# Two dense mixture-of-experts stages: expert columns dealt across the tiles, one gate spread per token group

**Profile.** How to read it: one execution, slowest core, us unless ns; L and a number is a source line. 1 busy time by engine, 2 the same in 40 slices (tenths; PEclk the granted TensorE clock), 3 DMA queues, 4 the chain that set the end, 5 groups by cost and what they waited for, 6 DMA issues and landing times. The chain is left out here.

```text
span 1880.7 us, 51323 instructions
## 1 busy us (share of the span) xinstructions
PE 1508.9 (80%) x17752; PEld 1015.1 (54%) x17783; DVE 1216.7 (65%) x2844; ACT 1166.5 (62%) x2291; POOL 922.1 (49%) x894
## 2 busy tenths in 40 slices
PE   3698996699985989659928999999955599954886
PEld 2365664344432666434416888888832366643664
DVE  4476774677774778566756777777645577857332
ACT  3266676455543999657756777777652499962342
POOL 3366776122223988613344444444421388964553
PEclk7799997799995999679959999999977599966999
DMA  5222210000003322010000000000001423231110
GB/s 169 79 65 56 67 47 1 6 1 0 0 7 94 95 81 73 2 45 0 0 5 2 3 3 3 3 3 3 3 6 49 138 81 89 64 91 31 41 51 16
DMA packets 73007, 73.95 MB, mean 39 GB/s; under 512 B 9984, under 2 KB 66278, under 8 KB 72560
## 3 DMA queue, kind: packets, MB, share of 16 engines
q1 hardware_dynamic: 69696, 65.06, 12.0%
q0 software_dynamic: 3120, 6.30, 1.2%
HBM read 40.79 MB, written 25.62 MB: 35 GB/s over the span
## 5 line engine op out<-in xcount | busy, mean ns | idle before, releaser
L1214 POOL TENSOR_TENSOR work<-work 128x512 f16<-128x512 f32 x384 | 435.1, 1159 | 152.9 <-ACT work L1052 138.2
L1126 DVE TENSOR_REDUCE work<-bank 128x4 f16<-128x512 f32 x384 | 257.9, 691 | 66.4 <-PE bank L971 64.1
L1051 ACT ACTIVATE work<-bank 128x512 f16<-128x512 f32 x384 | 243.6, 634 | 86.9 <-PE bank L983 80.3
L1052 ACT ACTIVATE work<-bank 128x512 f32<-128x512 f32 x384 | 244.8, 637 | 0.0
L786 POOL TENSOR_TENSOR work<-work 128x512 f16<-128x512 f32 x128 | 147.6, 1158 | 177.6 <-ACT work L653 176.5
L1601 POOL TENSOR_TENSOR work<-work 128x512 f16<-128x512 f32 x72 | 83.3, 1157 | 263.2 <-ACT work L1595 263.2
L1534 PE MATMUL bank<-xnT,stacks 128*128 (+1 forms) x744 | 202.6, 384 | 8.2 <-DVE work L1613 4.9
L971 PE MATMUL bank<-stacks 128*128 128x512 f16 x384 | 150.8, 395 | 31.0 <-DMA stacks<-in_k_rows 21.3
L1587 ACT ACTIVATE work<-bank 128x512 f32<-128x512 f32 x160 | 95.3, 597 | 109.3 <-PE bank L1534 109.0
L998 PE MATMUL bank<-stacks,work 128*128 128x9 f16 x1536 | 152.7, 168 | 8.3 <-POOL work L1214 6.4
L983 PE MATMUL bank<-work,stacks 128*128 128x128 f16 x1536 | 151.7, 222 | 0.5
(11 more groups left out here) (283 smaller groups left out, 3945.4 us busy)
## 6 DMA issues: line engine op xcount, KB each, us to landing
heads<-work SPq DMA_DIRECT2D x144, 128.0 KB, 2.4
stacks<-heads SPq DMA_DIRECT2D x192, 96.0 KB
work<-ctxT SPq DMA_DIRECT2D x24, 256.0 KB, 3.6
X<-in_x SPq DMA_DIRECT2D x4, 512.0 KB, 6.9
stacks<-in_ctx SPq DMA_DIRECT2D x4, 512.0 KB, 6.3
W_ffn<-in_F_up SPq DMA_DIRECT2D x1, 2048.0 KB, 7.5
W_ffn<-in_F_down SPq DMA_DIRECT2D x1, 2048.0 KB, 11.7
rows<-X SPq DMA_DIRECT2D x1, 2048.0 KB, 9.3
```

The source lines that it names most:

```text
L1051: act.activation(Phi[:, quad, :], ps[:], ACT.Exp, scale=scale)
L1052: act.activation(P32[:, quad, :], ps[:], ACT.Exp, scale=scale).then_inc(s["exp_done"], 1)
L1126: dve.tensor_reduce(dst, PS[quad % 2][:].rearrange("p (h k) -> p h k", h=4), AX, ALU.max).then_inc(s["max_done"], 1)
L1214: pool.tensor_tensor(Plo[:, quad, :], P32[:, quad, :], Phi[:, quad, :], ALU.subtract).then_inc(s["plo_pool"], 1)
```

**Timings so far.**

- time, median of 3 runs (range): 1882.71 us (1881.04 to 1883.44)
- the profiled execution: its own time / span of its trace: 1882.64 us / 1880.7 us
- mean granted TensorE clock, share of full speed: 0.885

**Computes.**

```python
# layer 0: 8 experts, top 2, hidden 176 each: 1408 hidden columns = 11 tiles of 128
h = silu(x @ w1[e]) * (x @ w3[e]);   y = sum_e gate[e] * (h @ w2[e])
# layer 1: 16 routed experts of 64 (top 4), and 2 shared ones of 64 without a gate: 1152 columns = 9 tiles
h = gelu(x @ up[e]);                 y = sum_shared h @ down[e] + sum_e gate[e] * (h @ down[e])
```

**Change tried.** The hidden columns are dealt to the tiles so that row p of every gated tile belongs to the same expert: tile t of layer 0 takes the columns 11p + t, a gated tile of layer 1 the columns 8p + t - 1 of the routed ones. So gate_sel has one block instead of 11 or 8, and one gate matmul per group of 512 tokens serves all its tiles, in a PSUM bank that alternates by group. The up weights are not moved: TensorE loads their halves with a stride of 11 or 8 elements. The rows of the down weights are dealt out while they are loaded: a list of small DMAs (9 in layer 1) put behind the attention's own on SyncE's queue, with a semaphore of its own, which ScalarE waits for in the router. Besides, the low half goes to VectorE in 3 tiles of a group instead of 6 (layer 0) or 5 (layer 1), the others to GpSimd, and the loop over groups is unrolled.

```diff
-    c["gate_sel0"] = gate_rows(8, [[((128 * t + r) // 176, r) for r in range(128)] for t in range(11)], 11,
-                               HID_SCALE / (W_SCALE * X_SCALE))
-    c["gate_sel1"] = gate_rows(16, [[(2 * t + r // 64, r) for r in range(128)] for t in range(8)], 8, HID_SCALE)
+    c["gate_sel0"] = gate_rows(8, [[(r // 16, r) for r in range(128)]], 1, HID_SCALE / (W_SCALE * X_SCALE))
+    c["gate_sel1"] = gate_rows(16, [[(r // 8, r) for r in range(128)]], 1, HID_SCALE)
...
+    down_loaded = [sem(f"down_loaded{l}") for l in range(2)]
     EXPERTS = {0: 8, 1: 16, 3: 8}
     TOP = {0: 2, 1: 4, 3: 1}
     TILES = {0: 11, 1: 9, 3: 32}
+    def mixed_rows(l, down):
+
+        dst = down.rearrange("p (t d) -> p t d", d=D)
+        if l == 1:
+            loads = [(dst[:, 0, :], A["F1_down"][:, 0:D])]
+            for b in range(8):
+                loads.append((dst[16 * b:16 * b + 16, 1:9, :], A["F1_down"][:, D * (b + 1):D * (b + 2)].rearrange("(p t) d -> p t d", t=8)))
+            return loads
+        loads = []
+        for b in range(11):
+            src = A["F0_down"][:, D * b:D * b + D]
+            r, end = 128 * b, 128 * b + 128
+            while r < end:
+                p, t = divmod(r, 11)
+                if t == 0 and end - r >= 11:
+                    many = (end - r) // 11
+                    rows = src[r - 128 * b:r - 128 * b + 11 * many, :].rearrange("(p t) d -> p t d", t=11)
+                    loads.append((dst[p:p + many, :, :], rows))
+                    r += 11 * many
+                else:
+                    some = min(11 - t, end - r)
+                    loads.append((dst[p:p + 1, t:t + some, :], src[r - 128 * b:r - 128 * b + some, :].unsqueeze(0)))
+                    r += some
+        return loads
+    def columns_of(l, half, t):
+
+        if l == 0:
+            return half.rearrange("p (c t) -> p t c", t=11)[:, t, :]
+        return half[:, D:].rearrange("p (c t) -> p t c", t=8)[:, t - 1, :] if t else half[:, 0:D]
...
-        loads = [(w[k], A[f"F{l}_{k}"]) for k in w]
+        loads = [(w[k], A[f"F{l}_{k}"]) for k in w if l == 3 or k != "down"]
...
+    def down_load_phase(l):
+        def sync(sp):
+            for dst, src in mixed_rows(l, ffn_weights(l)[0]["down"]):
+                sp.dma_start(dst, src).then_inc(down_loaded[l], 16)
+        return dict(sync=sync)
...
+            act.wait_ge(down_loaded[l], 16 * len(mixed_rows(l, w["down"])))
             for i in range(2):
                 some = slice(i * TILES[l] * 64, (i + 1) * TILES[l] * 64)
                 act.activation(w["down"][:, some], w["down"][:, some], ACT.Copy, scale=W_SCALE).then_inc(scaled, 1)
...
-        lo_on_dve = [t % 2 == 0 for t in range(n)]
+        lo_on_dve = [t % (4 if l == 0 else 3) == 0 for t in range(n)]
-        def gate_of(t):
-
-            return {0: t, 1: t - 1 if t else None, 3: t // 4}[l]
-
-        def gate_bank(t):
-            return PS[4 + ((t // 4) % 2 if l == 3 else t % 2)]
+        def gated(t):
+        def gate_bank(g):
+            return PS[4 + g % 2]
...
         def ok(g):
-            return not isinstance(g, int) or 0 <= g < NG4
+            return 0 <= g < NG4
 
         def rounds(eng, group):
-            group(0)
-            if NG4 > 1:
-                with eng.Fori(1, NG4) as g:
-                    group(g)
-            group(NG4)
+            for g in range(NG4 + 1):
+                group(g)
...
                     if ok(g):
                         tok = bass.ds(g * 512, 512)
                         N = g * n + t
-                        gt = gate_of(t)
                         if l == 0:
                             wait(pe, prod_done, N - before(t, 2) + 1)
-                            product(PS[2 + t % 2][:], lambda x: halves["up2"][:, x, 128 * t:128 * t + 128], lambda y: x16[:, y, tok])
-                        if gt is not None and (l != 3 or t % 4 == 0):
-                            wait(pe, hid_done, N - 4 if l == 3 else N - before(t, 2) + 1)
-                            pe.matmul(gate_bank(t)[:], gate_sel[:, 128 * gt:128 * gt + 128], gateT[:, tok], start=True, stop=True)
+                            product(PS[2 + t % 2][:], lambda x: columns_of(l, halves["up2"][:, x, :], t), lambda y: x16[:, y, tok])
+                        if t == 0:
+                            wait(pe, hid_done, (g - 1) * n)
+                            pe.matmul(gate_bank(g)[:], gate_sel[:, 0:128], gateT[:, tok], start=True, stop=True)
                         wait(pe, act_done, N - before(t, UB) + 1)
-                        product(PS[t % UB][:], lambda x: halves["up"][:, x, 128 * t:128 * t + 128],
+                        product(PS[t % UB][:], lambda x: columns_of(l, halves["up"][:, x, :], t),
                                 lambda y: x16[:, y, tok]).then_inc(up_ready, 1)
                     if late and not first:
                         down(*late)
...
@@ -1617,10 +1649,10 @@
                         prev = behind(g, t, before(t, 3))
                         if prev:
                             dve.wait_ge(lo_dve if lo_on_dve[prev[1]] else lo_pool, low_count(*prev))
-                        if gate_of(t) is None:
+                        if not gated(t):
                             last = dve.tensor_scalar(hid[:, t % 3, :], src, HID_SCALE, None, ALU.mult)
                         else:
-                            last = dve.tensor_tensor(hid[:, t % 3, :], src, gate_bank(t)[:], ALU.mult)
+                            last = dve.tensor_tensor(hid[:, t % 3, :], src, gate_bank(g)[:], ALU.mult)
                         last.then_inc(hid_done, 1)
                     late = behind(g, t, 1)
                     if late and lo_on_dve[late[1]]:
@@ -2216,6 +2248,8 @@
             else:
                 phases.append(merge(layer_norm(), first))
             phases.append(wide_attention(l) if l == 2 else narrow_attention(l))
+            if l < 2:
+                phases[-1] = merge(phases[-1], down_load_phase(l))
             ran.append("att")
         else:
             norm = layer_norm(halves=(l != 2), rows=(l == 3))
```

More of the change, by code:

```diff
@@ L1502, in before @@
             return m if t >= m else t + n - max(x for x in range(n) if x % m == t)
-        def gate_of(t):
-            return {0: t, 1: t - 1 if t else None, 3: t // 4}[l]
-        def gate_bank(t):
-            return PS[4 + ((t // 4) % 2 if l == 3 else t % 2)]
+        def gated(t):
+            return l == 0 or t > 0
+        def gate_bank(g):
+            return PS[4 + g % 2]
         def low_count(g, t):
@@ L1540, in down @@
                     wait(pe, y_stored, g)
-                    if l == 3:
-                        for p in range(3):
-                            pe.matmul(PS[6][:], b2_part[:, p, :], gateT[:, bass.ds(g * 512, 512)], start=(p == 0), stop=False)
                 product(PS[6][:], lambda x: halves["down"][:, x, 128 * t:128 * t + 128], lambda y: hid16[:, t % NH, y, :],
-                        start=(t == 0 and l != 3), stop=(t == n - 1)).then_inc(down_done, 1)
+                        start=(t == 0), stop=(t == n - 1)).then_inc(down_done, 1)
             def group(g):
@@ L1586, in group @@
                         wait(act, prod_done if l == 0 else hid_done, N - before(t, 3) + 1)
-                        act.activation(act_out[:, t % 3, :], PS[t % UB][:], func, scale=1.0 / (W_SCALE * X_SCALE),
-                                       **(dict(bias=w["b1"][:, t:t + 1]) if l == 3 else {})).then_inc(act_done, 1)
+                        act.activation(act_out[:, t % 3, :], PS[t % UB][:], func, scale=1.0 / (W_SCALE * X_SCALE)).then_inc(act_done, 1)
                     late = behind(g, t, 1)
```

**After the run.**

| | before | after |
|---|---|---|
| median (range) | 1883.08 us (1881.04 to 1883.58) | 1852.04 us (1850.84 to 1853.01) |
| the profiled execution / its span | 1882.64 / 1880.7 us | 1850.84 / 1848.8 us |
| mean granted TensorE clock | 0.885 | 0.885 |

A forecast was written before the change was run, and what follows sets the result against it. TensorE was taken to bound both expert stages. 29 us from fewer matmuls, plus 2 for the gate's wait, minus 2 for y's wait and low halves, gave 29 us: 1882.7 to 1854 us, range 1847 to 1864 us.

The forecast's parts named there:

- The main cause: Both expert stages: 136 fewer gate matmuls (80 in layer 0, 56 in layer 1) on TensorE, 29 us gained.
- the distance between matmuls: TensorE in the expert stages: about 0.216 us between matmul starts, from 25 us over 112 with idle time off.
- a longer wait for the stored y in layer 1: TensorE's wait, 2.2 us in 90, lengthens as a gate matmul that filled it goes; 2 us off, with GpSimd's share.
- GpSimd's low halves: Expert stages: GpSimd's share of the low halves adds some latency; charged within the 2 us taken off with y's wait.
- Unrolling changes little: Loop over groups in the expert stages: unrolling it was expected to change little, with no term in the sum.
- The gate's wait: Layer 0, head of a group: gate matmul no longer waits for the previous tile's hidden values, up to 2 us gained.
- ScalarE did not take over in layer 1: Layer 1: ScalarE comes close behind, 1.21 us a tile, as TensorE falls from about 1.5 to 1.30 us.
- The rival: Strided up-weight loads of 392 ns exceed the matmul in 720 loads: 127 us added, about 1980 us; slower overall 0.09.
- The dealt loads: Down-weight DMAs, issued behind the attention's last transfers, well before the router uses them: cost nothing that ends last.

**Why the prediction was right in the total, and where a step of it missed.**

The forecast was 1854 us within 1847 to 1864; measured were 1852.0 us, against 1883.1 before.

**The main cause, as forecast: fewer matmuls on the engine that sets the pace.** The change takes 136 gate matmuls of 0.216 us from TensorE, which is busy for 94 to 98% of the stretches of both expert stages, before and after, at full granted clock (2.4 GHz). With 136 such matmuls put back into the changed kernel it took 1873.2 us instead of 1852.0: 21.2 of the 31 us hang on them. The forecast's working for the distance between matmuls, 25 us with the idle time off over 112 instructions, gives 24.51 / 112 = 0.219 us and not 0.216. The distance itself holds: with the matmuls put back, 21 in a row started within 4.53 us, 0.216 each. The distance of 216 ns agrees with the Trainium skill, page "TensorE: Matmul & The Clock Gate", section "Back-to-back issue gap", which has N/2.4 + 2.5 ns for an isolated matmul at full clock, an estimate of 216 ns for 512 columns. The same section has 131 ns for a stream of weight loads and matmuls; here the stream keeps 216 ns, and the measurement decides.

**The size of that gain missed.** The sum took 136 x 0.216 = 29.4 us as gained and 2 us off, for a longer wait for the stored y in layer 1 and for GpSimd's low halves; the waits alone cost 6.0 us. In layer 0 ten matmuls fewer a group are 2.16 us, but the group shrank by only 1.63 us when compared with the kernel that has them put back: its first tile starts 0.50 us late instead of 0.28, waiting for VectorE's product of the last tile, and its first down product, which had been in time, is 0.31 us late behind the stored y. Those chains of other engines did not get shorter, and the gate matmuls had filled them. In layer 1 seven matmuls are 1.51 us and 1.30 us were gained, the wait for the stored y growing by one matmul, as the prediction said. Over eight groups the two stages give 23.4 us.

**Why the whole time shows 21.2 us and not 23.4.** Behind layer 1 the profiled execution of the changed kernel took 939.3 us and that with the matmuls put back 936.7, 2.6 us less for the same work. The difference arises in one stretch of layer 2's feed-forward, where TensorE makes short bursts of fp32 matmuls and waits for VectorE between them, and the granted clock changes between its two levels. From the first to the fifth such burst it was 32.1 us at a mean granted clock of 0.77 in the changed kernel, and 29.4 us at 0.85 with the matmuls put back; in the other profiled executions it was 31.8 to 32.2 us. So this part belongs to that execution and not to the change; what moved the clock is open.

**"Unrolling changes little" was wrong.** With the loop unrolled and nothing else changed, the kernel before took 1874.96 us instead of 1882.87: 7.9 us, a quarter of the whole gain. Of these, 6.7 us are the shorter groups. TensorE's late starts at the change of groups in layer 0 fell from 0.35 and 0.53 us to 0.02 and 0.34 us. Both wait for VectorE, which took 1.74 us from the sum into X over the statistics to the next product, and 1.50 us unrolled. In the loop its sequencer ran register operations for the statistics (93 ns in the median, 28 times in layer 0), and none when unrolled. That this register work, rather than the loop's turn as a whole, is the cause was not isolated.

**The gate's wait and the share of low halves.** The prediction gave up to 2 us for the wait of the gate matmul at the head of a group, which goes, and charged GpSimd's longer share of the low halves. That gate matmul started 0.15 us late in the kernel before, 1.2 us over eight groups, and 0.07 us late when unrolled. The unrolled kernel before and the changed one with its matmuls put back differ by this wait and by the share of low halves at once (and by the strided weight loads and the dealt loads, which cost nothing, see below). A group of layer 0 takes 24.81 us in the first and 24.51 in the second, 2.4 us over eight groups, and one of layer 1 the same; so the sum of the two is a small gain. The whole times, 1874.96 and 1873.20 us, agree with this but are too close to show it. With the shares as before the changed kernel took 0.63 us more for each group of layer 0 and no more than 0.05 us for one of layer 1 (1854.91 us in all, 2.9 more). VectorE has idle time in layer 0 on average (19.9 us busy of 25), but the low halves, the sum into X and its statistics stand ahead of the product that the next tile waits for. So the new share is a gain in layer 0 and no cost in layer 1; the prediction had the sign of it wrong.

**ScalarE did not take over in layer 1.** The prediction had it close behind, with 1.21 us a tile against TensorE's 1.30. It still sat idle before its activations for 13.1 us of 80, and TensorE's only growing wait there is the one for y, which ScalarE scales once in a group.

**The total came out right because misses cancel, which is luck.** By the groups the matmuls gave 23.4 us, unrolling 6.7 and the gate's wait with the share 2.3, together 32.4 us; by the whole times 21.2, 7.9 and 1.8, together 30.9 us. Forecast were 29.4 from the matmuls, 2 from the gate's wait, nothing from unrolling, and 2 lost to the wait for y and the low halves. So the waits took 6 us of the matmuls' gain, and unrolling, put at nothing, gave about as much back. The parts are steps of one path from the kernel before to the one after and must add up; taken in another order they could have other sizes.

**The rival did not come.** The strongest way to a slower kernel was a strided weight load of 392 ns that sticks out behind a matmul. The load rose from 98 to 136 ns in layer 0 and stayed hidden: with contiguous loads in its place the kernel took 1851.91 us, the same. For a load of 128 columns the section "LDWEIGHTS (loading the stationary operand)" of the page "TensorE: Matmul & The Clock Gate" of the Trainium skill has columns/1.2, an estimate of 107 ns: the contiguous load is a little faster, the strided one slower, and both fit behind 216 ns.

**The dealt loads cost nothing that ends last**, as forecast, though no run left them out alone. The transfers of layer 0's down weights in SyncE's timeline of the changed kernel:

```profile
263.09 24.09 SPq L1385 DMA_DIRECT2D W_ffn<-in_F_down  x31
```

They are issued by 287.2 us. When they land the profile does not show; those of layer 1 land 2.4 to 2.7 us after their issue. The router's exponentials, behind which ScalarE waits for them, run at 335.0 us, and ScalarE goes on to the down weights without a pause at 335.4 us. In the kernel before the exponentials run at 336.3 us, and in the other kernels between 335.4 and 336.1.

**What to carry to other kernels.**

Work taken from the engine that sets the pace is worth its full time only where nothing else was hidden behind it: look for the joints (here the change of groups, once in 62 to 110 matmuls), and take off what the other engines' chains leave open there. An engine with a fifth of its time free can still hold up the limiting one if an extra job sits in its queue ahead of what is waited for, and moving small work off that queue, or unrolling its loop, then can pay. A difference of 2 or 3 us in a whole time can come from a stage that the change does not touch, so compare the changed stage by itself. A weight load that grows from 98 to 143 ns costs nothing while matmuls start 216 ns apart; longer ones were not measured.

**What the runs showed of the hardware that was not expected.**

A weight load of 128 x 128 fp16 took 98 ns from neighbouring elements, 136 ns with a stride of 11 elements and 143 ns (median) with 8, which the trace shows as this line of layer 1:

```profile
L1571 PEld LDWEIGHTS bank<-xnT,stacks x166: 98/143/153, 820.3 to 899.9; 128*128 128x128 f16 x166
```

Its minimum of 98 ns is the shared tile, which has no stride. In VectorE's statistics of layer 0 the same instruction took 294 ns (median) in the kernel with the hardware loop and 276 ns unrolled. The same bursts of fp32 matmuls in layer 2, with the waits between them, took 32.1 us at a mean granted clock of 0.77 and 29.4 us at 0.85.
